# Local attention in a six-layer stack: the calls of four engines in another order, table loads as calls of their own

**Profile.** One profiled execution on the slowest core, in us unless ns is written; L12 is line 12 of the kernel. 1 busy time (PEld: TensorE's weight loads), 2 busy tenths in 40 slices (PEclk: granted clock), 3 DMA queues, 4 the chain that ended last, 5 costly groups with the idle time before them and its releaser, 6 DMA issues. The chain is left out here.

```text
span 1472.6 us, 58309 instructions; the slowest of 8 cores (1457.8 to 1472.6 us)
## 1 busy us (share of the span) xinstructions
PE 1176.2 (80%) x24870; PEld 873.6 (59%) x24870; DVE 1142.7 (78%) x2979; ACT 867.5 (59%) x1817; POOL 712.4 (48%) x686
## 2 busy tenths in 40 slices
PE   4246888888888889987875798998778888898885
PEld 2135666666676677766642466666556666665663
DVE  5888988999899998854234888897878888898761
ACT  5345555555566666563233477777667776776662
POOL 1436666666667676765111444443434444453420
PEclk9566787777889888998757899999999999999995
DMA  4000000000000000000032011131131131121010
GB/s 120 1 1 3 3 4 4 4 3 4 4 4 4 4 4 5 4 4 4 3 104 81 12 31 30 31 106 30 29 106 30 31 106 31 58 79 30 16 43 9
DMA packets 23379, 43.43 MB, mean 29 GB/s; under 512 B 4849, under 2 KB 15537, under 8 KB 22354
## 3 DMA queue, kind: packets, MB, share of 16 engines
q1 hardware_dynamic: 23122, 39.71, 9.1%
HBM read 22.27 MB, written 0.26 MB: 15 GB/s over the span
## 5 line engine op out<-in xcount | busy, mean ns | idle before, releaser
L2095 PE MATMUL ps<-layer_wqkv,xs 128*128 128x512 f32 x392 | 189.9, 615 | 20.1 <-DVE k_parts L2380 5.9
L1494 DVE TENSOR_TENSOR_SCAN ps<-small_consts,ps 128x64 f32<-128x64 f32 x512 | 150.1, 293 | 22.8 <-DVE rc_resets L1448 0.9
L634 POOL TENSOR_TENSOR rc_state_decayed<-rc_state,rc_p 128x256 f32<-128x256 f32 x128 | 91.9, 718 | 94.1 <-DVE rc_state L1509 92.8
L2079 POOL TENSOR_TENSOR pr<-pr,rs 128x1024 f32<-128x1024 f32 x32 | 60.9, 1902 | 133.0 <-DVE rs L2442 133.0
L2095 PEld LDWEIGHTS ps<-layer_wqkv,xs 128*128 128x128 f32 x392 | 71.6, 197 | 84.7 <-issue 83.8
L1481 DVE TENSOR_TENSOR ps<-rc_thresholds,ps 128x60 f32<-128x60 f32 x512 | 113.1, 221 | 10.5
L2291 ACT ACTIVATE pt<-ps 64x512 f32<-64x512 f32 x128 | 75.5, 590 | 60.9 <-PE ps L2160 58.6
L2052 POOL COPY xs<-xa 64x160 f32<-64x160 f32 x33 | 15.8, 478 | 175.8 <-PE ps L2095 107.1
L2073 POOL TENSOR_TENSOR kr<-kr,k_parts 128x1024 f32<-128x1024 f32 x33 | 77.7, 2355 | 41.7 <-DVE k_parts L2380 41.2
L2147 PE MATMUL ps<-kt,qt 64*32 64x64 f32 x4096 | 67.2, 222 | 32.1 <-ACT kt L2269 27.0
L2244 ACT ACTIVATE squares<-ps 128x1024 f32<-128x1024 f32 x65 | 66.6, 1024 | 43.9 <-PE ps L2095 43.0
(11 more groups left out here) (319 smaller groups left out, 3455.9 us busy)
## 6 DMA issues: line engine op xcount, KB each, us to landing
vs<-vs SPq DMA_DIRECT2D x33, 384.0 KB, 3.5
layer_wqkv<-in_wqkv SPq DMA_DIRECT2D x6, 1536.0 KB, 8.7
vs<-vs SPq DMA_DIRECT2D x32, 128.0 KB, 3.4
layer_wo_pairs<-in_wo SPq DMA_DIRECT2D x6, 512.0 KB, 8.8
layer_w<-in_w SPq DMA_DIRECT2D x6, 341.0 KB, 7.0
layer_w<-in_w SPq DMA_DIRECT2D x6, 192.0 KB, 6.2
x_stream<-in_x SPq DMA_DIRECT2D x4, 256.0 KB, 8.0
gate_wff<-in_L_attn_Wff SPq DMA_DIRECT2D x3, 256.0 KB, 3.2
```

The costliest lines, as they stand in the source:

```text
L634: return pool.tensor_tensor(out, x, y, ALU.mult)
L1494: dve.tensor_tensor_scan(links[:, to:to + SCAN], s.ratios, links[:, link(k):link(k) + SCAN], 0.0, ALU.mult, ALU.add).then_inc(q["resets"], 1)
L2095: ins = pe.matmul(ps[:, bank0 + m, :], xs[:, j % 2, HALO:HALO + TILE], wqkv[:, l % 2, col + 512 * m:col + 512 * m + 512], start=True, stop ...
```

**Starting point.**

- three runs, us: 1487.03, 1488.58, 1472.59
- median: 1487.03
- the profiled execution: its own time / span of its slowest core: 1474.43 / 1472.6
- spans of the eight cores: 1457.8 to 1472.6
- busy over the whole span: PE, PEld, DVE, ACT, POOL: 80%, 59%, 78%, 59%, 48%
- busy from 700 to 1450 us: PE, PEld, DVE, ACT, POOL, of 750 us: 620.32, 445.50, 559.54, 471.29, 284.13 us
- granted TensorE clock from 700 to 1450 us: 0.93

**Task.**

```python
def local_attention(q, k, v):              # 16 heads of 64, window 32
    bk2, bv2 = (look(bk), look(bv))        # own window and the one before
    sim = jnp.einsum('bhwie,bhwje->bhwij', bq, bk2) * QK_SCALE
    sim = jnp.where(mask, -jnp.finfo(sim.dtype).max, sim)
    attn = jax.nn.softmax(sim, -1)
    out = jnp.einsum('bhwij,bhwje->bhwie', attn, bv2)
...
def attn_layer(x, Wqkv, qs, ksc, Wo):
    q, k, v = jnp.split(x @ Wqkv, 3, -1)   # 128 -> 3 x 1024
    q = l2norm(q) * qs
    k = l2norm(k) * ksc
    ...                                    # rotary tables on q and k
    return local_attention(q, k, v) ... @ Wo
def ffn_layer(x, g, bln, W1, b1, W2, b2):
    mu = x.mean(-1, keepdims=True)
    var = ((x - mu) ** 2).mean(-1, keepdims=True)
    xn = (x - mu) / jnp.sqrt(var + 1e-05) * g + bln
    a, gate = jnp.split(xn @ W1 + b1, 2, -1)
    return a * jax.nn.gelu(gate, approximate=False) @ W2 + b2
for i in range(6):
    x = attn_layer(shift_tokens(x), ...) + x
    x = ffn_layer(shift_tokens(x), ...) + x
```

**Modification.** In the loops of GpSimd, TensorE, ScalarE and VectorE some steps change places within the body; no step, operand or semaphore is added or taken away. GpSimd adds the query's two rotary products ahead of making the next rotary table. TensorE turns both halves of the probabilities before the first feed-forward projection. ScalarE copies half of the turned probabilities ahead of the first Gelu, the values ahead of the third Gelu, and takes the first half of the softmax ahead of the norms. VectorE centers the feed-forward values ahead of the sums of the softmax and adds the output ahead of normalising the queries. The two table loads, which stood at the end of `ff_rstd` and of the last `ff_gelu`, become calls in the loop, at the same points of ScalarE's order.

```diff
--- before.py
+++ after.py
@@ -2082,8 +2082,8 @@
                 pool.wait_ge(s.tabs_in, 32)
                 for i in range(FIRST, LAST):
                     tile(probabilities, i - 2)
+                    tile(add_q, i)
                     tile(table, i + 1)
-                    tile(add_q, i)
                     tile(tokens, i + 1)
                     tile(add_k, i)
 
@@ -2220,8 +2220,8 @@
                     tile(similar, i + 1, 0)
                     tile(similar, i + 1, 1)
                     tile(turn_p, i, 1)
+                    tile(turn_p, i, 0)
                     ff(ff_in, i, 0)
-                    tile(turn_p, i, 0)
                     tile(keys, i + 2)
                     ff(ff_in, i, 1)
                     tile(values, i + 1)
@@ -2331,7 +2331,12 @@
                     act.wait_ge(q["ln_sums"], 2 * p + 2)
                     own(act.activation(fq[:, 0:n], ps[:, FF0 + 1, 0:n], ACT.Ln, scale=1.0 / D, bias=1e-5))
                     act.activation(fq[:, 0:n], fq[:, 0:n], ACT.Exp, scale=-0.5).then_inc(q["rstd"], 1)
+
+                def gelu_set(p):
                     act.preload_act_table_set(GELU)
+
+                def exp_set(p):
+                    act.preload_act_table_set(LN_EXP)
 
                 def ff_gelu(p, j):
                     k, n, m = PARTS[p][0] % 2, width(p), CH[j]
@@ -2341,24 +2346,23 @@
                     act.wait_ge(q["w1_mm"], NCH * p + j + 1)
                     act.activation(gel[0:m, j, 0:n], ps[0:m, FF0 + 1, 0:n], ACT.Gelu, bias=vecs[0:m, k, 6 + j:7 + j])\
                        .then_inc(q["gelu"], 1)
-                    if j == NCH - 1:
-                        act.preload_act_table_set(LN_EXP)
 
                 act.preload_act_table_set(LN_EXP)
                 for i in range(FIRST, LAST):
                     ff(ff_shift, i - 1)
+                    tile(turned_p, i - 1, 1)
                     ff(ff_gelu, i - 1, 0)
-                    tile(turned_p, i - 1, 1)
                     tile(turned_p, i - 1, 0)
                     tile(squares, i + 1, 1)
                     ff(ff_gelu, i - 1, 1)
                     tile(key_halo, i + 1)
+                    tile(values, i)
                     ff(ff_gelu, i - 1, 2)
+                    ff(exp_set, i - 1)
                     tile(outputs, i - 1, 0)
                     tile(outputs, i - 1, 1)
+                    tile(softmax, i, 0)
                     tile(norms, i + 1)
-                    tile(softmax, i, 0)
-                    tile(values, i)
                     tile(softmax, i, 1)
                     ff(ff_values, i)
                     tile(squares, i + 2, 0)
@@ -2366,6 +2370,7 @@
                     ff(ff_squares, i)
                     tile(turned_k, i + 1)
                     ff(ff_rstd, i)
+                    ff(gelu_set, i)
 
             @block.vector
             def _(dve):
@@ -2478,8 +2483,8 @@
                 dve.wait_ge(s.tabs_in, 32)
                 for i in range(FIRST, LAST):
                     tile(key_norm, i)
+                    ff(ff_center, i - 1)
                     tile(sums, i - 1)
-                    ff(ff_center, i - 1)
                     tile(query_parts, i + 1)
                     ff(ff_normed, i - 1)
                     tile(square_sums, i + 1, 0)
@@ -2493,8 +2498,8 @@
                     ff(ff_hidden, i - 1, 2)
                     tile(square_sums, i + 1, 1)
                     ff(ff_residual, i - 1)
+                    tile(add_output, i - 1)
                     tile(query_norm, i + 1)
-                    tile(add_output, i - 1)
 
                 for b in range(2):
                     t0 = LEAD + BL * b
```

**Outcome.** Run time went down by 0.69%.

| | before | changed |
|---|---|---|
| median of 20 runs each, us | 1485.29 | 1477.7 |
| ratio of the times | | 0.9931, 95% interval 0.9906 to 0.9957 |
| profiled execution: own time / span of its slowest core | 1474.43 / 1472.6 | 1464.22 / 1462.4 |
| spans of the eight cores | 1457.8 to 1472.6 | 1447.6 to 1462.4 |
| key copy to last key copy, median of the cores | 599.4 | 584.7 |

The ratio compares undisturbed runs; the two medians hold disturbed ones too, with one half of the chip at a lower clock. By the ratio the changed kernel is 0.7% faster, some 10 us of 1485.

What follows compares the result with a forecast made beforehand. No single engine was taken to bound the kernel; a chain of waits passes between five engines. Terms summed as 5 + 4 + 2 - 1 = 10 us, 0.7%, giving likeliest 1477 us, range 1461 to 1490.

Steps and rivals of the forecast that it cites:

- filled holes on ScalarE: Idle ScalarE before the first and third Gelu, filled by early copies: 0.15 us on each of 32 periods, 5 us gained.
- a collision that ends: VectorE's feed-forward normalisation no longer behind GpSimd's addition, its factor being ready in time: 4 of 6.7 us gained, five places.
- shorter changes of layer: At five changes of layer the key copy no longer waits for the sums: 0.4 us each, 2 us gained.
- a small loss on VectorE: Query normalisation waits for the output projection, centering for its column sum; mostly in slack, 1 us charged in all.
- four steps of VectorE on the scores: In VectorE's chain the second hidden product follows these, so little of ScalarE's filled holes would reach the end.
- The way to the other side: Both new VectorE waits, some 1 us, reach the end in 17 feed-forward periods, gains do not: 1504 us; over 1% slower: 0.10.

**Why the prediction of 10 us came out, and which of its steps did not.**

The prediction summed four terms to 10 us (1477 us), from filled holes on ScalarE, a collision that ends, shorter changes of layer, and a small loss on VectorE. The kernel took 1477.7 us, ratio 0.9931. To split this, time was counted in periods, from the end of one key copy to the end of the next, each taken on the shortest of the eight cores: 28 of the 32 periods of the windowed stage lost 9.8 us. Nine of the 28 are wide (feed-forward work on 256 columns), four narrow (on 34 to 170), 13 plain (none), two the first ones. The total was right; its parts are these, after the rows of the kernel before on which the first one rests (timeline, one wide period):

```profile
1173.38 2.42 ACT L2291 ACTIVATE pt<-ps 64x512 f32<-64x512 f32 x4
...
1176.75 0.47 ACT L2342 ACTIVATE gel<-ps,layer_vectors 128x256 f32<-128x256 f32 x1
...
1177.25 0.48 DVE L2467 SCALAR_TENSOR_TENSOR hid<-ps,layer_vectors,gel 128x256 f32<-128x256 f32 x1 [0.61 <-ACT gel L2342]
```

- **The main cause is the exchange of the turned probabilities: 5.5 us, and it was put too low, with a wrong reason.** The prediction gave all filled holes 0.15 us per period, 5 us over 32 periods, because four steps of VectorE on the scores would hold the second hidden product. Moved alone in the kernel before, this exchange took 0.56 to 0.71 us off each of nine wide feed-forward periods and at most 0.15 off any other: 517.8 to 512.3 us. With everything else changed and it alone put back, the sum rose from 508.0 to 515.4 us and the ratio to 0.9977. The trace before had shown it, in the rows above: the second hidden product stood idle 0.61 us for the second Gelu, so ScalarE, with its four copies behind the first Gelu, held it, and not VectorE. The stretch from the first to the third feed-forward projection went from 6.0 to 5.3 us. How much of this is TensorE's call of the pair and how much ScalarE's was not tested.
- **The values ahead of the third Gelu: a filled hole without a gain of its own.** The hole of 1.31 us vanished from the trace, but with the copy alone put back wide and plain periods stayed and the two narrowest got shorter by 0.7 us together: 507.3 against 508.0 us. The prediction counted every filled hole as a gain of its share; this one lies off the path, and where little feed-forward work is ahead of it the copy even delays the table load behind the Gelu.
- **The end of the collision: right in what and nearly in how much, wrong in who.** The prediction took 4 us for it, credited to centering ahead of the sums and to a ScalarE that is earlier. The normalisation of the feed-forward values took 2.5 us in four of the nine wide periods before, and 0.42 after; ending it, in the steps from the kernel with the turned probabilities alone to the one with all of ScalarE's and GpSimd's exchanges, took 1.04 to 1.20 us off each of the four, 4.5 us. Centering was not needed there: with both of VectorE's exchanges put back the normalisation stayed at 0.43 us, with a lead of 0.1 us over GpSimd, which had started 0.1 us ahead before. Any one of ScalarE's early values, its early half of the softmax and GpSimd's exchange could be taken out beside VectorE's two; whether one of ScalarE's calls alone suffices is argued and not shown. In the changed kernel it is not the factor's time that decides, as the prediction had it: the factor is ready 1.3 us before the normalisation starts, which stands behind VectorE's own later query products (2.02 us behind the key copy instead of 0.75). The step that ended the collision also took 2.1 us off the plain periods (219.2 to 217.2), which the prediction had in its 0.15 us, and cost 0.7 us in narrow ones.
- **The fifth place of that collision lies outside the 28 periods.** The prediction counted five such places. The fifth is period 14, where in the profiled execution of the kernel before five of the eight cores had the normalisation at 2.46 us; the period took them 18.9 to 20.2 us, the others 17.65. In all four kernels with the output addition ahead of the query's normalisation no core had it; in all seven without, two to six cores had. What this gives in the time of the slowest core no run separates: in the kernel before the three cores without it had been 1.4 us longer in the period ahead.
- **Changes of layer, 0.4 us each from centering: the right wait in the wrong place.** The prediction had the key copy wait for the sums at the five changes of layer. In the kernel before ScalarE waited for the centered values, ahead of the key copy, 4.6 us in five places, four of them not at a change of layer. With centering alone put back, four of the five changes of layer became shorter, by 0.35 us each (21.70 to 21.34 us), and twelve plain periods 0.4 to 0.5 us longer (16.56 to 17.06 in ten): ScalarE then waited 8.4 us in 16 places, against 1.8 us in one with the whole change. But these waits come from the early output addition: with both of VectorE's exchanges put back they were 5.1 us in five places.
- **The loss on VectorE, 1 us: near in the 28 periods.** Its two exchanges together cost 1.4 us there (506.6 to 508.0). Taken singly they look quite different: without centering the changed kernel loses 3.6 us, without the early output addition it wins 2.5. Centering is worth 3.6 us where the addition is ahead and 1.1 us where it is not (505.5 against 506.6 us). The early addition delays VectorE's later calls: in six wide periods it moves the query's normalisation behind the start of GpSimd's key addition, where it takes 3.02 us instead of 1.22, which costs 0.14 to 0.26 us each, and in periods 6 and 8 it costs 0.6 and 0.5 us without that. The times of the kernels do not confirm the loss: the ratio is 0.9931 with both exchanges, 0.9944 without them and 0.9957 with centering alone, in overlapping intervals, and the end of the collision in period 14 counts on the other side.
- **The way to the other side** (both waits of VectorE reach the end in each feed-forward period, 1504 us) did not come: the two waits cost 1.4 us net, not 1 us in each of 17 periods.

The account closes in this order of steps: 5.5 us from the turned probabilities, 5.7 us from ScalarE's two other calls and GpSimd's exchange (512.3 to 506.6; 4.5 of them the collision), less 1.4 us for VectorE, is 9.8 us. How the 5.7 us divide between the early values and the early softmax can't be said, since each covers for the other. That the sum came out is in part luck: the holes gave 6.7 us (5.5 and 1.2) where 5 was set, the collision 4.5 where 4 was, and the changes of layer with VectorE's loss gave -1.4 where +1 was.

The length of the collision is explained by the engines excluding each other. In the kernel with the turned probabilities alone, GpSimd's addition took 2.36 us from 1319.99 us on, and VectorE's operation, issued at 1320.10 us, ended only 0.29 us behind it. The Trainium skill, page "SBUF — State Buffer", section "Terms", says that VectorE and GpSimd share a port pair that is held for a whole instruction, and that the loser blocks fully; these rows agree, with 2.54 us for an operation of 0.42.

**What to carry to other kernels.**

A hole in an engine's time is worth something only if the call behind the hole, and not another engine, ends the wait of the next one: look at what stood idle for it (here a product that waited 0.61 us for a Gelu), and then move the calls that stand between two links of that chain, not those that fill the largest hole. Where two engines start within 0.1 to 0.2 us of each other on operands that exclude each other, any edit that shifts one of them can win or lose two microseconds; look at the order of their starts, on every core, before crediting the edit. Put parts of a reordering back one at a time and in pairs: here one that lost 3.6 us and one that won 2.5 us when put back singly won 1.4 us when put back together. And a measure that takes the shortest core of each period hides what hits only some cores: here the collision in period 14, on six of eight cores in a kernel that looked 1.4 us better.

**What the runs showed of the hardware.**

- On the cores where it is shortest, a period of 16 to 23 us mostly repeats to 0.04 us across cores and runs; a few take one of two lengths. So differences of 0.1 us per period can be told apart in traces, where the time of the whole kernel can't resolve 5 us.
- A VectorE operation on two SBUF operands behind a running GpSimd operation takes the rest of that one and then 0.13 to 0.15 us less than its own length: 0.42 us of work ended 0.29 us behind GpSimd's, and 1.22 us of work, issued 0.40 us into an addition of 2.35 us, took 3.02 us, while VectorE's reductions and its products out of PSUM ran beside GpSimd at their usual 1.21 us. The other way round it is cheap: GpSimd's addition, started 0.02 to 0.16 us behind VectorE's 0.42 us of work, took 2.48 to 2.62 us instead of 2.36.
- TensorE's granted clock was 1.00 in the wide periods compared here and 0.86 in one stretch of 24 us, which came up at about the same place in both kernels (1070 to 1094 us before, 1062 to 1086 us in the changed one).
